# Opening reordered, first mixing spread over three groups, Wo product evacuated by other engines: linear attention with a channel mix on eight cores

### What is the reference?

```python
xn = (x - mean) / sqrt(var + 1e-5)
q, k, v = heads(xn @ wq.T), heads(xn @ wk.T), heads(xn @ wv.T)      # 16 heads of 64
qf, kf = elu(q) + 1, elu(k) + 1
denom = sum(qf * sum_s(kf), -1) + 1e-6
attn = merge((qf @ (kf.T @ v)) / denom) @ wo.T + bo
x_prev = shift xn by one row, first row zero
xr = mu_r * xn + (1 - mu_r) * x_prev
xk = mu_k * xn + (1 - mu_k) * x_prev
ffn = sigmoid(xr @ W_r.T) * (relu(xk @ W_k.T) ** 2 @ W_v.T)
y = x + attn + ffn
```

### Which lines change?

In the opening all eight groups' first key halves come before all second ones, for TensorE, VectorE and ScalarE alike; the sums run three groups ahead of the key features, `sums(2)` to `sums(7)` stand before the exponentials they used to follow, one dummy activation stands ahead of the first sums, and the loads of x for groups 2 to 7 are issued ahead of weight pieces 2 to 7. The mixing of phase 2's first tile, still in the last three groups of phase 1, is cut into 16 single operations placed between the features, with four product tiles (two pairs, in the x buffers) in place of one pair. The 16 halves of the Wo product stand after column blocks 0, 2, 4 and 5 of the `W_k` product (before: 2, 3, 4, 5), ScalarE writes ten of them and VectorE six (before: eight each), and the broadcast of the reciprocals stands one block later in these tiles. The copies of the key sums go from two per head pair to two per bank, with a matching layout of `km` and of the constant `bcm`. The first residual load waits for the first tile's mixing.

```diff
...
+    PROD0 = [[x_tm[p][:, 0:512], x_tm[p][:, 512:1024]] for p in range(2)]
...
+    P_DVE = (0, 2, 8, 10, 12, 14)
+    def p_done(s, n):
+        on_dve = n in P_DVE
+        before = sum((m in P_DVE) == on_dve for m in range(n + 1))
+        return (sem["dv_p"], len(P_DVE) * s + before) if on_dve else (
+            sem["ac_p"], (16 - len(P_DVE)) * s + before)
+    P_AT = (0, 2, 4, 5)
...
-    MIX0 = {NGG - 3: (0, 1, 2), NGG - 2: (3, 4, 5, 6), NGG - 1: (7,)}
-
     NS = 8
-    def kjob(gg, h):
-
-        return 8 * (gg // 4) + 4 * h + gg % 4 if gg < NS else 2 * gg + h
-
-    def vjob(gg, h):
+    def job(gg, h):
...
         return NS * h + gg if gg < NS else 2 * gg + h
...
-        for blk in range(2):
-            for h in range(2):
-                if blk == 0:
-                    weight_half(h)
-                for gg in range(4 * blk, 4 * blk + 4):
-                    if h == 0:
-                        pe.wait_ge(sem["dv_xt"], gg + 1)
-                    k_half(gg, h)
-
-                    if (blk, h) == (0, 0) and 1 <= gg <= 2:
-                        x_transposes(gg + 1)
-                    if (blk, h) == (0, 1) and 2 <= gg:
-                        x_transposes(gg + 2)
-                    if (blk, h) == (1, 0) and gg <= 5:
-                        x_transposes(gg + 2)
+        for h in range(2):
+            weight_half(h)
+            for gg in range(NS):
+                if h == 0:
+                    pe.wait_ge(sem["dv_xt"], gg + 1)
+                k_half(gg, h)
+                if h == 0 and gg == 1:
+                    x_transposes(2)
+                    x_transposes(3)
+                if h == 0 and 2 <= gg <= 5:
+                    x_transposes(gg + 2)
...
-                if i == 0 and 2 <= dc <= 5:
-
-                    for n in range(4 * (dc - 2), 4 * (dc - 1)):
+                if i == 0 and dc in P_AT:
+                    for n in range(4 * P_AT.index(dc), 4 * P_AT.index(dc) + 4):
                         d, h = n // 2, n % 2
                         if n == 0:
                             pe.wait_ge(sem["dv_kvt"], s + 1)
+                            pe.wait_ge(sem["dv_qf"], NCH * (ti + 1))
                         if n >= 4:
-                            pe.wait_ge(sem["ac_p" if h else "dv_p"], NCH * s + d - 1)
+                            pe.wait_ge(*p_done(s, n - 4))
                         pe.matmul(PS[n % 4][:, :], kvT[:, d, :], WT["wo"][:, d, HS[h]],
                                   start=True, stop=True).then_inc(sem["pe_p"], 1)
-                if dc == 5:
+                if dc == (6 if i == 0 else 5):
                     if ti == 0:
                         pe.wait_ge(sem["d_bcm"], 16)
                     pe.wait_ge(sem["dv_rec"], ti + 1)
                     if i == 0:
-                        pe.wait_ge(sem["dv_p"], NCH * (s + 1))
-                        pe.wait_ge(sem["ac_p"], NCH * (s + 1))
+                        for n in range(12, 16):
+                            pe.wait_ge(*p_done(s, n))
                     bc(0)
-                if dc == 6:
+                if dc == (7 if i == 0 else 6):
                     pe.wait_ge(sem["dv_qn"], NCH * ti + 2)
                     bc(1)
...
-                for d in range(3 * b, 3 * b + n):
-                    dve.tensor_copy(km[s][0:64, d, d // 4 * 2:d // 4 * 2 + 1],
-                                    kvp[0:64, d - 3 * b, 128:129])
-                    m = dve.tensor_copy(km[s][64:128, d, d // 4 * 2 + 1:d // 4 * 2 + 2],
-                                        kvp[64:128, d - 3 * b, 128:129])
+                c0 = 34 * 3 * b
+                dve.tensor_copy(km[s][0:64, c0:c0 + 34 * n - 33:34], kvp[0:64, :, 128])
+                m = dve.tensor_copy(km[s][64:128, c0 + 1:c0 + 34 * n - 32:34],
+                                    kvp[64:128, :, 128])
             m.then_inc(sem["dv_ext"], 1)
...
+        def mix_first(lo, hi):
+            for n in range(lo, hi):
+                if n % 2 == 0:
+                    mix_r(0, n // 2, PROD0[n // 2 % 2][0])
+                else:
+                    mix_k(0, n // 2, PROD0[n // 2 % 2][1])
...
+        stats(0)
+        apply(0)
+        stats(1)
+        x_evacuate(0)
+        apply(1)
+        w_cast(0)
+        w_cast(1)
+        x_evacuate(1)
+        stats(2)
+        k_min(0, 0)
+        stats(3)
+        apply(2)
+        k_feature(0, 0)
+        apply(3)
+        x_evacuate(2)
+        for gg in range(1, NS):
+            k_min(gg, 0)
+            if gg + 3 < NS:
+                stats(gg + 3)
+            if gg + 2 < NS:
+                x_evacuate(gg + 2)
+            k_feature(gg, 0)
+            if gg + 3 < NS:
+                apply(gg + 3)
+            if gg == 5:
+                w_cast(2)
+            if gg == 6:
+                w_cast(3)
+        for gg in range(NS):
+            k_min(gg, 1)
+            k_feature(gg, 1)
+            if gg in (1, 2, 5, 7):
+                w_cast({1: 4, 2: 5, 5: 6, 7: 7}[gg])
...
+            if gg == NGG - 2:
+                mix_first(2, 3)
+            if gg == NGG - 1:
+                mix_first(7, 9)
             k_min(gg, 0)
+            if gg == NGG - 3:
+                dve.wait_ge(sem["pe_v"], 2 * (NGG - GPT))
+                dve.wait_ge(sem["d_xn0"], 16 * (NTILES // 2))
+                pad(0)
+            if gg == NGG - 2:
+                mix_first(3, 4)
+            if gg == NGG - 1:
+                mix_first(9, 10)
             k_feature(gg, 0)
             if gg + 1 < NGG:
                 x_evacuate(gg + 1)
@@ -528,14 +539,20 @@
             if gg > NG and gg % NG == 1:
                 extract(gg // NG - 1)
             if gg == NGG - 3:
-                dve.wait_ge(sem["pe_v"], 2 * (NGG - GPT))
-                dve.wait_ge(sem["d_xn0"], 16 * (NTILES // 2))
-                pad(0)
-            for c in MIX0.get(gg, ()):
-                mix_r(0, c, th[0])
-                mix_k(0, c, th[1])
+                mix_first(0, 1)
+            if gg == NGG - 2:
+                mix_first(4, 6)
+            if gg == NGG - 1:
+                mix_first(10, 13)
             k_min(gg, 1)
+            if gg == NGG - 3:
+                mix_first(1, 2)
+            if gg == NGG - 2:
+                mix_first(6, 7)
+            if gg == NGG - 1:
+                mix_first(13, 14)
         k_feature(NGG - 1, 1)
+        mix_first(14, 16)
...
+            def p_evacuate(n):
+                dve.wait_ge(sem["pe_p"], 16 * s + n + 1)
+                dve.tensor_copy(PW[s][:, n // 2, HS[n % 2]],
+                                PS[n % 4][:, :]).then_inc(sem["dv_p"], 1)
+            if i == 0:
+                p_evacuate(0)
+                p_evacuate(2)
...
-                for d in range(NCH):
-                    dve.wait_ge(sem["pe_p"], 16 * s + 2 * d + 1)
-                    dve.tensor_copy(PW[s][:, d, HS[0]],
-                                    PS[2 * d % 4][:, :]).then_inc(sem["dv_p"], 1)
+                for n in P_DVE[2:]:
+                    p_evacuate(n)
...
+            if gg >= 1:
+                act.wait_ge(sem["ac_id"], gg)
...
+        def products_first(c):
+            if c >= 2:
+                act.wait_ge(sem["dv_mk"], c - 1)
+            else:
+                act.wait_ge(sem["dv_xn"], NGG - GPT + c + 1)
+            products(0, c, PROD0[c % 2][0], PROD0[c % 2][1])
...
+        act.activation(eT[0][:, 0:1], epsln, AF.Square)
         sums(0)
+        sums(1)
         rstd(0)
         rstd(1)
         w_cast(0)
         w_cast(1)
         sums(2)
+        sums(3)
         rstd(2)
+        k_exp(0, 0)
         rstd(3)
+        for gg in range(1, NS):
+            if gg + 3 < NS:
+                sums(gg + 3)
+            k_exp(gg, 0)
+            if gg + 3 < NS:
+                rstd(gg + 3)
+            if gg == 5:
+                w_cast(2)
+            if gg == 6:
+                w_cast(3)
+        for gg in range(NS):
+            k_exp(gg, 1)
+            if gg in (1, 2):
+                w_cast(3 + gg)
+        for gg in range(NS):
+            v_evacuate(gg, 0)
+            if gg == 1:
+                w_cast(6)
+            if gg == 2:
+                w_cast(7)
+            if gg == 3:
+                sums(8)
+            if gg == 5:
+                rstd(8)
+                sums(9)
         for gg in range(NS - 1):
             v_evacuate(gg, 1)
+            if gg == 0:
+                rstd(9)
+            if gg == 3:
+                sums(10)
...
+            if gg == NGG - 2:
+                products_first(2)
+            if gg == NGG - 1:
+                products_first(5)
             k_exp(gg, 0)
             if gg + 2 < NGG:
                 rstd(gg + 2)
+            if gg == NGG - 2:
+                products_first(3)
             v_evacuate(gg, 0)
-            for c in MIX0.get(gg, ()):
-                if c > 0:
-                    act.wait_ge(sem["dv_mk"], c)
-                products(0, c, th[0], th[1])
+            if gg == NGG - 3:
+                products_first(0)
```

(75 more changed lines are left out.)

### What did one profiled run look like?

The page is one execution under the profiler, slowest core; times in us unless marked ns, Lnnn a source line. Parts: engine busy times, 40 slices in busy tenths (PEclk is TensorE's granted clock), DMA queues, the critical chain, the costliest instruction groups (busy, mean ns, idle before and its releaser), DMA issues.

```text
span 1737.5 us, 26892 instructions; the slowest of 8 cores (1733.9 to 1737.5 us)
## 1 busy us (share of the span) xinstructions
PE 1664.4 (96%) x8496; PEld 768.4 (44%) x8496; DVE 1131.2 (65%) x1785; ACT 806.3 (46%) x1434; POOL 168.6 (10%) x91
## 2 busy tenths in 40 slices
PE   3699999999999899999999999999999999999998
PEld 1245555455554344444444444443444444444443
DVE  3425555665556767667677677776766767767673
ACT  3456666566665444343443443435344344343440
POOL 0000000000000101102111111110111111112010
PEclk8699999999999999999999999999999999999999
DMA  8406757557431312223122131230312313213111
GB/s 248 139 28 124 142 124 145 118 126 140 117 96 61 98 48 76 74 74 99 49 74 92 55 98 62 61 122 25 98 56 68 105 47 94 73 59 113 49 49 61
DMA packets 73194, 155.91 MB, mean 90 GB/s; under 512 B 4192, under 2 KB 47328, under 8 KB 72032
## 3 DMA queue, kind: packets, MB, share of 16 engines
q1 hardware_dynamic: 62656, 143.71, 27.3%
q0 software_dynamic: 10400, 10.49, 4.9%
HBM read 114.34 MB, written 50.33 MB: 95 GB/s over the span
## 4 chain that ended last, share of the span: by engine, by line
PE 91%; DVE 3%; ACT 3%; issue 2%; DMA 0%; DVEq 0%; ACTq 0%; SPq 0%
PE B L348 13%; PE B L338 13%; PE B L358 13%; PE B L295 13%; PE B L262 12%; PE B L173 12%; PE B L188 11%; PE B L200 2%; PE B L159 1%; DVE aT L410 1%; ACT sq L626 1%; ACT sq L629 1%; PE B L282 1%; ACT eT L648 1%; PE B L303 1%
## 5 line engine op out<-in xcount | busy, mean ns | idle before, releaser
L173 PE MATMUL B<-WT_wk,XF 128*128 128x512 bf16 x1024 | 257.5, 398 | 24.1 <-DVE XF L401 9.1
L807 POOL TENSOR_TENSOR xb<-xb,bo_bc 128x1024 f32<-128x1024 f32 x64 | 156.9, 2452 | 1133.0 <-DMA xb<-x 968.3
L776 ACT ACTIVATE th<-B 128x512 f32<-128x512 f32 x128 | 76.4, 597 | 393.1 <-PE B L338 238.6
L188 PE MATMUL B<-WT_wv,XF 128*128 128x512 bf16 x1024 | 243.0, 381 | 2.7 <-ACT v_tm L656 1.9
L348 PE MATMUL B<-WT_wvf,k_act 128*128 128x512 bf16 x1024 | 241.9, 379 | 0.4
L338 PE MATMUL B<-WT_wr,xr 128*128 128x512 bf16 x1024 | 241.9, 379 | 0.0
L295 PE MATMUL B<-xk,WT_wkf 128*128 128x512 bf16 x1024 | 232.9, 379 | 0.0
L262 PE MATMUL B<-XF,WT_wq 128*128 128x512 bf16 x1024 | 224.3, 379 | 1.4 <-DVE qm L546 1.4
L598 DVE SCALAR_TENSOR_TENSOR th<-th,B 128x512 f32<-128x512 f32 x128 | 88.0, 687 | 195.0 <-PE B L348 192.0
L749 ACT ACTIVATE eT<-aT 128x512 f32<-128x512 f32 x128 | 80.1, 630 | 192.6 <-DVE aT L568 192.6
L648 ACT ACTIVATE eT<-aT 128x512 f32<-128x512 f32 x128 | 80.6, 629 | 189.4 <-DVE aT L410 189.4
(11 more groups left out here) (74 smaller groups left out, 1753.7 us busy)
## 6 DMA issues: line engine op xcount, KB each, us to landing
x_tm<-x SPq DMA_DIRECT2D x64, 512.0 KB, 4.9
xb<-x SPq DMA_DIRECT2D x64, 512.0 KB, 3.7
y<-xb SPq DMA_DIRECT2D x64, 512.0 KB, 2.8
xnt<-XF SPq DMA_DIRECT2D x16, 1024.0 KB, 7.0
XF<-xnt SPq DMA_DIRECT2D x14, 1056.0 KB, 9.5
wst<-wk SPq DMA_DIRECT2D x4, 1024.0 KB, 14.7
wst<-wv SPq DMA_DIRECT2D x4, 1024.0 KB, 12.9
WT_wq<-wq POOLq DMA_DIRECT2D x2, 1024.0 KB, 13.5
```

What stands on the lines that cost most here:

```text
L173: m = pe.matmul(PS[b][:, :], XF[q][:, c, ts], WT["wk"][:, c, HS[h]], start=(c == 0), stop=(c == NCH - 1))
L188: m = pe.matmul(PS[b][:, :], XF[q][:, c, ts], WT["wv"][:, c, HS[h]], start=(c == 0), stop=(c == NCH - 1))
L807: gp.tensor_tensor(xb[ga % 3], xb[ga % 3], bo_bc, ALU.add).then_inc(sem["gp_xb"], 1)
```

### How long did it take before?

| | |
|---|---|
| time, median of 3 (lowest to highest) | 1738.97 us (1738.28 to 1739.47) |
| the profiled execution's own time | 1739.23 us |
| its span on the slowest core (all: 1733.9 to 1737.5) | 1737.5 us |
| TensorE busy | 1664.4 us, 96% of the span |
| VectorE, ScalarE busy | 1131.2 us (65%), 806.3 us (46%) |
| share of the chain that ended last: TensorE, VectorE, ScalarE | 91%, 3%, 3% |
| one matmul, means of five lines (128x128 by 128x512) | 379 ns |
| one key half on VectorE, ScalarE, VectorE (means) | 691, 629, 692 ns |

### What did the forecast say?

TensorE was taken to set the end over nearly the whole run, so only its idle or slow stretches give time back: 1739 - 20 (opening) - 10 (passage) - 4 (Wo product and key-sum copies) = 1705 us, range 1695 to 1719.

### Faster or slower?

New time over old: 0.968, so faster.

The changed kernel takes 1684.1 us (median) against 1738.9 us for the kernel before; the ratio is 0.968, 95% interval 0.966 to 0.970. The profiled execution took 1683.8 us, its span 1682.0 us on the slowest core (core 3; before, core 1).

What follows compares the result with a forecast made beforehand.

Steps and rivals of the forecast that it cites:

- the second block: In the old opening: each half waits for VectorE, ScalarE sums, VectorE again, 6.3 us per half against 2.2 without sums.
- The opening: First eight groups: sums ahead, 4.6 us a group, first half 2.5 us sooner, end near 76 from 97; saves some 20 us.
- The passage: Into phase 2: 16 mixing steps fit VectorE's gaps, removing TensorE's 8.9 us wait and low clock; 10 of 11.7 us.
- Wo product and key-sum copies: First tile of each sequence: shorter waits, reciprocal off the path; about 2 us for each sequence, 4 in all.
- The way to a slower kernel: First halves at 6.3 us, second at 3.6, mixing stall kept, two new Wo waits of 1.5: 1742 us; slower 0.02.

### Why the direction was right and the size wrong

**Main cause.** The gain of 54.8 us (1738.9 to 1684.1) is first of all the opening, the first eight groups of 128 rows: with it alone put back the changed kernel takes 1717.7 us, 33.6 more. What makes the opening faster is that ScalarE and VectorE run ahead, not the order of the key halves: with the two blocks of four groups and the load order of before kept, and the sums, stats, transposes and evacuations run ahead, the kernel takes 1687.8 us, so all but 3.7 us of that gain remains. In the kernel before, the third to the eighth key half were each one round through the engines in sequence. For the third and fourth that round was `k_min`, exponential, feature, evacuation of the next group's transposes, key half; a piece of its chain of waits (core 1; start us, us, what; in this order L410, L648, L418, L401, L173) shows 6.8 us from one key half to the next, 3.6 of them TensorE at the low clock. In the four halves after them (the second halves of groups 0 to 3, where the prediction spoke of the second block) the sums of a later group stood in the round, 6.3 us each.

```profile
34.13 3.59 PE B L173 x8
37.88 0.70 DVE aT L410
38.72 0.64 ACT eT L648
39.45 0.06 DVE kf_tm L418
...
40.06 0.69 DVE XF L401
...
40.89 3.59 PE B L173 x8
```

**The opening, forecast 20 us, measured 33.6: the failed step.** The mechanism, sums beside the feature chain, was right; the time given to the eight first key halves was too long. The prediction set VectorE's 3.9 us a group beside ScalarE's 4, took 4.6 for the round, and gave the last three groups 11 us. The changed kernel on core 1, by VectorE's features:

| us from the start | forecast | measured |
|---|---|---|
| group 4's first half done | 45 | 39.0 |
| group 7's first half done | 56 | 47.8 |
| last second half done | 76 | 67.2 |

The round is 3.8 us, and ScalarE sets it, being busy for 3.5 of them; from one group's sums (L652) to the next its chain of waits reads:

```profile
30.96 1.16 ACT sq L652 x2
...
33.45 0.15 DVE st_all L380
...
34.73 1.16 ACT sq L652 x2
```

Groups 5 to 7 have no more sums beside them and take 2.9 us each in place of 3.7. Putting the sums behind the exponentials of groups 1 to 4 alone brings the 6.3 us round back and costs 11.6 us (1695.7). The eight second halves were forecast at VectorE's pace, 20 us, and came in 19.4. TensorE does not wait for that pace: it finishes them in 14.1 us, four banks ahead, and goes on with value halves, of which only the first four wait for a feature (1.7 us in all). The prediction had no term for this; cutting the lead to two banks cost 2.2 us. The prediction also took 97 us as the old end, where the last `k_min` begins; that feature is done at 99.2. So the opening's last feature is done 32.0 us earlier, not 21, and group 8 begins 35.0 us earlier on core 1 (128.6 to 93.6).

**The clock.** The prediction counted the low clock in the passage from phase 1 to phase 2; for the opening it named it, but gave it no term of its own. Between first key half and first value half the granted clock was 0.72 on average and is 1.00 now, and the same instructions take 32.9 us instead of 46.4; the idle time fell by 15.8 us. Idle and low clock were thus about equal parts of the gain there. The Trainium skill, "TensorE: Matmul & The Clock Gate", section "What's actually happening", has the clock follow how busy TensorE has lately been; the trace agrees, 3.58 us for a key half between idle gaps against 1.73 us in dense stretches.

**The passage, forecast 10 us: right.** With the mixing of phase 2's first tile put back in runs the kernel takes 1694.6 us, 10.5 more, and TensorE again waits 7.2 us for features. The mixing steps fit into VectorE's gaps as forecast.

**Wo product and key-sum copies, forecast 4 us together: the second mis-sized term.** Copying the key sums one head pair at a time again costs 6.9 us alone (1691.0). The prediction looked at the first tile of each sequence in phase 2 only; the same copies run at the end of the first sequence, in the middle of phase 1, where TensorE waited 3.4 us for them (1.7 now) and then, on core 1, ran 2.7 us longer at the low clock. With the copies put back the span grew by 3.9 us on core 0, where the clock held, and by 8.3 on core 1, where it fell. The three parts put back alone sum to 51.0 us. If the parts simply add up, 3.8 of the 54.8 are left for the `Wo` product, which was not run alone; they need not, since with the copies put back TensorE waits 2.6 us at the start of phase 2, where it waited 1.4 in the kernel before and 0.4 in the changed one. The waits at the `Wo` product and the broadcast behind it fell from 6.3 to 1.7 us over the two tiles.

**The way to a slower kernel** needed the old 6.3 us round for all eight first halves, second halves at the low clock, as long a stall at the mixing and two new waits of 1.5 us at the `Wo` product. The round is 3.8 us, the second halves run at the full clock and the stall is gone; the new waits did come, but with 0.9 us in each sequence.

**Open.** Of the opening's 33.6 us, putting the sums back behind the exponentials accounts for 11.6. The rest must lie in the first key half's earlier start (3.4 us on core 1, forecast 2.5), the evacuations that no longer stand behind features, the sums of group 3 (those of group 2 stood ahead of the first exponential in both kernels), TensorE's lead, and the value halves (3.0 us: 35.0 less 32.0); beyond the lead's 2.2 us these were not tried apart.

### What carries over to other kernels?

Where engines alternate in one round, see what can run ahead of it, price the round that is left by its longest engine alone, and look which items need no such round; a reserve on every round (4.6 us for 3.8 here) adds up. In a kernel that is full of TensorE work, time lost to a wait can come twice, as idle time and as the low clock behind it. And look up every place where a shortened piece of code runs, not only the one where the change first meets the eye.

### What did the runs show of the hardware?

With the key sums copied one head pair at a time, TensorE waits 3.4 us for these copies at the end of the first sequence, on all eight cores. In one execution the granted clock fell behind this wait on some cores and not on others: the next key half took 3.62 us on core 1 and 1.89 on core 0. In the changed kernel the wait at this place is 1.7 us, and the clock fell behind it on none of the eight cores.

VectorE's copies of one column from PSUM (64 partitions each) took 153 and 165 ns, for the two halves of the partitions, and those of three columns 162 and 174 ns; a sequence's sixteen copies kept VectorE busy for 2.5 us, its six copies for 1.0. The Trainium skill, "VectorE: DVE Perf Modes", section "The TRN2 errata", gives a VectorE operation from PSUM 120 cycles at 0.96 GHz besides its length, which is an estimated 126 to 128 ns for one to three columns. The trace agrees that the length hardly counts, 9 ns for two more columns, but shows 26 to 46 ns more than the page's figure.
